# Where a hand-ordered attention and MoE kernel places its side work: sixteen pairs of take-outs moved from VectorE to ScalarE, and four lines of its order tables changed

## The chip, the cores and the metric

The kernel runs on one core of a Trainium2 chip. The time is device microseconds (us) for one launch, in fast runs. The engines of the core work side by side, each on its own list of instructions, and meet at semaphores: PE (TensorE, matmuls; PEld is its weight load), DVE (VectorE), ACT (ScalarE), POOL (GpSimd), SP (only DMA issues here). Half a per cent of the time is 8 us.

## The reference

Eight sequences of 512 tokens, 256 wide. A gated cross-attention with 16 heads of 16, then a gated block of causal self-attention and a mixture of eight experts:

```python
x = x + tanh(g_xattn) * attention(layernorm(x), ctx, ctx)          # "cross"
z = layernorm(x)
h = z + causal_attention(rope(rmsnorm(z, g1) @ wq), ..., wv) @ wo   # "own"
n = rmsnorm(h, g2)
topw, topi = top_k(softmax(n @ w_router), 2)                        # 2 of 8 experts, each 704 wide
y = h + sum over the two of topw * (silu(n @ wg) * (n @ wu)) @ wd
x = x + tanh(g_ffn) * y
```

All in float32, eight sequences (called batches, `b` = 0 to 7, `LAST` = 7).

## The kernel before, in words

The program has two blocks. The first (up to about 1084 us) does both attentions, the router, and for each token writes its normalised row into a list of its expert in memory (`scatter`). The second (from 1088 us) runs the experts over these lists; the change does not touch it. It starts when all of the first is done.

**The order of the first block.** It is written out by hand in tables of times. A step `i` (-1 to 7) has 8 stages `s`; a stage has 16 units, and unit `u` of the tables is `128 i + 16 s + n`. In each unit PE multiplies one score tile twice: once for the maximum over the keys (`max_ps`, lines 659 and 662, a ring of `MAX_RING` = 3 tiles in PSUM, read by DVE's TENSOR_REDUCE into `neg`, line 971), and once, one stage of heads later, transposed and with the negated maximum added as extra rows (`key_ps`, lines 676 and 679, two tiles, read by ACT's exponential into `probs`, line 867). PE's `pv_ps` (line 697) multiplies `probs` by the values.

**The way of a stage's maxima.** After the 16 maxima of a stage, POOL splits them into three bf16 parts (`split_neg`, `neg_parts`, lines 1308 to 1311); PE turns the parts early in the next stage (`neg_turn`, `turn_ps`, line 710); ACT copies the result (`neg_rows`, line 932) and sends it by DMA into `q_stack`. PE waits for POOL in `neg_turn`.

**The side work.** The rest is hung between the units. Each engine walks through the units and calls `extra(u)`, which looks whether one of its tables has an entry. PE transposes and projects rows into one PSUM tile called `aux` (line 729 for the transposes), used by eleven kinds of work in turn; whoever comes next waits until it is read (`aux_free`). The transposed rows of `xn` (table HN1_TURNS) and of the normalised `h` (HN2_TURNS) leave `aux` with a weight per partition: `take_out` on DVE, line 1077, two halves for each batch. Other transposes leave it on ACT (`evacuate`, line 873). X1_SUMS gives the units in which DVE adds the gated cross-attention to `x` (line 1131) and takes its statistics (BN_STATS, line 1135), in two halves.

**POOL's list** is `body`, stage by stage: rotations of q or k (`rotate`, L1318 to L1263), `x1_rows`, splits, then all but the last of the stage's weight pieces (`split_piece`: L1281, L1282, DMAs L1271 and L1285; PIECES_IN_STEP says how many each stage does, 64 in all), then `hn2_rows` (L1288, L1289, L1347: the normalised `h`, which PE's transposes of HN2_TURNS wait for), `base_rows` (L1354, L1355), `split_neg`, `values`, `scatter` (L1375 and four indirect DMAs L1377; SCATTER_STAGES), and the last piece. In stages 0 and 5 `hn2_rows` goes first (`soon`, line 1384). Of each eight pieces four are 704 columns wide, two 512 and two 256.

The tables and `body` are at lines 142 to 179 and 1381 to 1415, ACT's side work at line 879 and after, DVE's at 1079 and after.

Of the kernel before, what the change touches and what calls it, by code (L numbers as in the profile page):

```python
# [29 lines left out]
DC = D // P  # L30
# [99 lines left out]
def at(i, *units):  # L130

    return tuple(128 * i + u for u in units)


def stage(i, s):
# [8 lines left out]
C_TURNS = {1: at(-1, 26, 30), 2: at(-1, 66, 70), 3: at(0, 52, 56), **{b: at(b - 3, 26, 30) for b in range(4, B)}}  # L144
X1_SUMS = {b: at(b - 2, 118, 128) for b in BATCHES} | {0: at(-1, 112, 114), 1: at(0, 46, 48), LAST: at(LAST - 2, 112, 114)}
X1_ENDS = {b: at(b - 1, 4) for b in BATCHES} | {0: at(-1, 116), 1: at(0, 50), LAST: at(LAST - 2, 116)}
# [27 lines left out]
SCATTER_STAGES = {b: (stage(b + 2, 5), stage(b + 2, 6)) for b in BATCHES} | \  # L174
    {LAST - 4: (stage(LAST - 2, 2), stage(LAST - 2, 3)), LAST - 3: (stage(LAST - 1, 2), stage(LAST - 1, 4)),
     LAST - 2: (stage(LAST - 1, 7), stage(LAST, 0)), LAST - 1: (stage(LAST, 3), stage(LAST, 4)), LAST: (stage(LAST, 7),) * 2}
PIECES_IN_STEP = {-1: (0, 0, 1, 1, 1, 1, 1, 1), 0: (2, 0, 0, 0, 1, 2, 2, 2), LAST - 2: (0, 0, 2, 2, 0, 0, 2, 1),
                  LAST - 1: (2, 0, 0, 2, 1, 2, 2, 1), LAST: (0,) * 8}

# [92 lines left out]
def flamingo_block(nc, x, ctx, g_xattn, g_ffn, wq, wk, wv, wo, w_router, wg, wu, wd, g1, g2, out):  # L272
# [25 lines left out]
    with outer:  # L298
# [23 lines left out]
        with ExitStack() as st:  # L322
# [532 lines left out]
            def _(act):  # L855
# [19 lines left out]

                x_turns, c_turns, att_turns = (times(t) for t in (X_TURNS, C_TURNS, ATT_TURNS))
                hn1_rows, v_halves, h_squares, choices = times(HN1_ROWS, 2), times(V_HALVES), times(H_SQUARES, QT), times(CHOICES)

                def extra(u):
# [14 lines left out]
                    if u - 2 in c_turns:  # L894
                        b, c, _ = c_turns[u - 2]
                        act.wait_ge(m["c_parts"], b * 6)
                        evacuate("c", b, c, flat_k)
                    if u - 3 in v_halves:
                        b, c, _ = v_halves[u - 3]
                        values_read(act, "own", b)  # L900
                        aux_full(act, "v", b, c)
                        act.activation(v_of[value_tile("own", b)][:, 2 * c:2 * c + 2, :, 0:DH],
                                       aux[:, :].rearrange("p (t h d) -> p t h d", t=2, d=DH), ACT.Copy).then_inc(m["aux_free"], 1)
# [3 lines left out]
                    if u in h_squares:  # L907
                        b, _, t = h_squares[u]
                        if t == 0:
                            aux_free(act, "wo", b, DC - 1)  # L910
                            over(act, m["h_rstd"], b)
                        over(act, m["h_sq"], b * QT + t)
                        act.activation(sq[:, :], h[:, t, :], ACT.Square, accum_out=ss[:, t:t + 1]).then_inc(m["h_sq"], 1)
                    if u - 3 in choices and choices[u - 3][1] == 0:
                        b, _, _ = choices[u - 3]
                        act.wait_ge(m["gap_r"], b + 1)
                        act.activation(e_gap[:, :], gap[:, :], ACT.Exp).then_inc(m["gap_exp"], 1)
# [32 lines left out]
            def _(dve):  # L950
# [66 lines left out]
                q_halves, k_halves, x_stats, x1_ends = times(Q_HALVES), times(K_HALVES), times(X_STATS, QT + 1), times(X1_ENDS)  # L1017
                hn1_turns, hn2_turns = times(HN1_TURNS), times(HN2_TURNS)
                x1_sums, h_sums, choices, places = times(X1_SUMS, 2), times(H_SUMS), times(CHOICES), times(PLACES)

# [53 lines left out]

                def take_out(name, b, c, dst, scale):
                    aux_full(dve, name, b, c)
                    v.tensor_scalar(dst[:, c, :], aux[:, :], scale[:, c:c + 1], None, ALU.mult).then_inc(m["aux_free"], 1)

                def extra(u):
                    if u - 2 in hn1_turns:  # L1080
                        b, c, _ = hn1_turns[u - 2]
                        if b:
                            aux_full(dve, "v", b - 1, DC - 1)
                        take_out("hn1", b, c, hn1_t, g1_sb)
                    if u - 2 in hn2_turns:
                        b, c, _ = hn2_turns[u - 2]
                        take_out("hn2", b, c, hn2_t, g2_sb)
                    if u - 3 in q_halves:
# [140 lines left out]
            def _(pool):  # L1229
# [151 lines left out]
                def body(step):  # L1381
                    for s in range(8):
                        now = stage(step.i, s)
                        soon = s in (0, 5)
                        if soon:
                            for b, _ in due(HN2_STAGE, now):
                                hn2_rows(b)
                        for b, k in due(ROTATE_STAGES, now):
# [12 lines left out]
                        for n in pieces_in(now)[:-1]:  # L1401
                            split_piece(n)
                        if not soon:
                            for b, _ in due(HN2_STAGE, now):
                                hn2_rows(b)
                        for b, _ in due(BASE_STAGE, now):
# [295 lines left out]
```

## Time and profile before

| | us |
|---|---|
| median of 3 runs (lowest, highest) | 1591.73 (1591.48, 1598.66) |
| the execution that was profiled | 1598.66 |
| its span in the trace | 1596.1 |
| busy in the span: PE / PEld | 1441.4 (90%) / 883.4 (55%) |
| busy: DVE / ACT / POOL | 995.8 (62%) / 760.3 (48%) / 880.0 (55%) |
| mean granted clock of TensorE | 0.962 of full speed |

The profiled execution is the highest of the three, 6.9 us above the median. Busy shares are over the whole span, of which the second block, bound by PE, is a third; the first block has its own limits. In the rows further down the number in brackets is the idle time of the engine just before the instruction, and behind the arrow stands whose end released it.

### The profile page before, as it was taken

Reading aid. Unit: us, or ns where it says so; the run is one execution under the profiler, and the core shown is the slowest. Engines: PE = TensorE matmul, PEld = TensorE weight load, DVE = VectorE, ACT = ScalarE, POOL = GpSimd, SP = SyncE. Lnnn points to the kernel's source line nnn. Section 1 sums busy time; section 2 is a strip of 40 time slices with the busy share of each in tenths; the row PEclk is TensorE's granted clock in tenths of the full one; section 3 lists DMA queues with packets and bytes.
Section 4 is the critical chain, followed back from the end, with each engine's and each line's share of the span. In section 5 each row is a group of like instructions: output and inputs, shape, how many; then the busy total and the mean of one; then the engine's idle time right before and its main releaser. Section 6 shows DMA issues by size and latency. Waiting matters only on the chain. (4 is left out here: it accounts for less than half of the span.)

```text
span 1596.1 us, 31704 instructions
## 1 busy us (share of the span) xinstructions
PE 1441.4 (90%) x9439; PEld 883.4 (55%) x9439; DVE 995.8 (62%) x2360; ACT 760.3 (48%) x1749; POOL 880.0 (55%) x1146
## 2 busy tenths in 40 slices
PE   3999999999999999999999998843999999999997
PEld 1232334344444444444444454422999999999996
DVE  5788767667767766767866656331555555555554
ACT  1566665665665654665655455501333333333332
POOL 7475766974977976876878677441222222222222
PEclk9899999999999999999999999956999999999999
DMA  6665355564565564664554555226252553355221
GB/s 199 180 176 176 94 177 179 163 206 136 155 206 161 174 204 147 179 206 142 166 181 124 185 158 175 75 72 263 42 147 40 149 148 99 93 149 150 38 39 14
DMA packets 116519, 230.20 MB, mean 144 GB/s; under 512 B 20102, under 2 KB 82950, under 8 KB 114311
## 3 DMA queue, kind: packets, MB, share of 16 engines
q1 hardware_dynamic: 76690, 148.18, 31.0%
q0 software_dynamic: 26032, 69.82, 15.6%
q10 hardware_dynamic: 13636, 10.18, 2.4%
q8 instruction: 86, 1.41, 0.4%
q14 instruction: 75, 0.61, 0.1%
HBM read 135.10 MB, written 93.14 MB: 143 GB/s over the span
## 5 line engine op out<-in xcount | busy, mean ns | idle before, releaser
L971 DVE TENSOR_REDUCE neg<-max_ps 128x1 f32<-128x512 f32 (+3 forms) x864 | 543.1, 665 | 270.2 <-PE max_ps L662 168.8
L867 ACT ACTIVATE probs<-key_ps 128x512 f32<-128x512 f32 (+3 forms) x1024 | 497.0, 519 | 394.2 <-PE key_ps L676 190.7
L659 PE MATMUL max_ps<-k_stack,q_stack 96*128 96x512 bf16 (+3 forms) x1024 | 356.5, 352 | 32.9 <-DVE neg L971 17.6
L676 PE MATMUL key_ps<-q_stack,k_stack 99*128 99x512 bf16 (+3 forms) x1024 | 352.4, 345 | 24.9 <-ACT probs L867 15.8
L1510 POOL DMA_INDIRECT out<-part,whose x71 | 110.9, 1561 | 389.8 <-DVE part L1544 322.2
L1642 PE MATMUL up_ps<-weights,rows_t 128*128 x1278 | 292.4, 382 | 6.0 <-DMA weights<-w_split 5.0
L1642 PEld LDWEIGHTS up_ps<-weights,rows_t 128*128 128x128 f32 x1278 | 233.5, 190 | 44.4 <-issue 6.6
L659 PEld LDWEIGHTS max_ps<-k_stack,q_stack 96*128 96x128 bf16 x1024 | 101.1, 99 | 222.7 <-DVE neg L971 125.6
L676 PEld LDWEIGHTS key_ps<-q_stack,k_stack 99*128 99x128 bf16 x1024 | 100.7, 98 | 131.7 <-ACT probs L867 68.3
L1666 PE MATMUL y_ps<-weights,hidden_t 128*128 x1207 | 160.7, 287 | 1.4 <-DVE hidden_t L1564 1.4
L1666 PEld LDWEIGHTS y_ps<-weights,hidden_t 128*128 128x128 f32 x1207 | 147.7, 189 | 1.7 <-issue 1.7
L697 PE MATMUL pv_ps<-probs,v_cross 128*32 128x512 f32 (+3 forms) x1024 | 133.1, 591 | 3.4 <-ACT out_t L927 2.3
L1605 ACT ACTIVATE hidden_t<-hid_ps 128x512 fp32r<-128x512 f32 (+1 forms) x142 | 61.9, 488 | 134.3 <-PE hid_ps L1655 134.3
L1595 ACT ACTIVATE silu<-up_ps 128x512 f32<-128x512 f32 (+1 forms) x142 | 66.0, 465 | 111.9 <-PE up_ps L1642 111.9
L662 PE MATMUL max_ps<-squares_b 128*128 128x128 bf16 x512 | 113.8, 222 | 0.0
L679 PE MATMUL key_ps<-squares_b 128*128 128x128 bf16 x512 | 113.3, 222 | 0.0
L697 PE MATMUL pv_ps<-probs,v_own 128*32 128x512 f32 (+3 forms) x1024 | 105.6, 483 | 2.8 <-ACT out_t L927 1.8
L1308 POOL TENSOR_SCALAR neg_parts<-neg 128x16 bf16<-128x16 f32 x64 | 16.3, 255 | 163.3 <-DVE neg L971 154.2
L1554 DVE TENSOR_TENSOR hidden<-silu,up_ps 128x320 f32<-128x320 f32 x71 | 34.6, 488 | 100.7 <-ACT silu L1595 100.7
L1584 ACT ACTIVATE rows_t<-rows_ps,g_sb 128x128 fp32r<-128x128 f32 x142 | 44.3, 363 | 99.6 <-PE rows_ps L1619 99.6
L1282 POOL TENSOR_TENSOR w_parts<-w_in,w_parts 128x704 fp32r<-128x704 f32 (+2 forms) x64 | 86.1, 1346 | 5.4
L1564 DVE TENSOR_TENSOR hidden_t<-hid_ps,hidden_t 128x512 fp32r<-128x512 f32 x71 | 49.1, 692 | 45.7 <-ACT hidden_t L1605 45.7
(202 smaller groups left out, 1965.1 us busy)
## 6 DMA issues: line engine op xcount, KB each, us to landing
w_split<-w_parts POOLq DMA_DIRECT2D x32, 704.0 KB, 5.7
weights<-w_split SPq DMA_DIRECT2D x8, 2816.0 KB
weights<-w_split SPq DMA_DIRECT2D x8, 1280.0 KB
rows<-rows_in ACTq DMA_DIRECT2D x71, 129.0 KB, 2.1
w_split<-w_parts POOLq DMA_DIRECT2D x16, 512.0 KB, 3.8
kept_sb<-kept SPq DMA_DIRECT2D x16, 512.0 KB, 6.1
parts_cross_k<-parts_k SPq DMA_DIRECT2D x48, 128.0 KB
parts_cross_q<-parts_q SPq DMA_DIRECT2D x48, 128.0 KB
```

The source lines that it names most:

```text
L659: r = mm(ps[:, 0:keys], q_stack[g][0:KROWS, hd, qt * P:(qt + 1) * P], k_stack[g][0:KROWS, hd, 0:keys], start=True, stop=not own)
L662: r = mm(ps[:, qt * P:keys], ident_b, mask_qk, start=False, stop=True)
L676: r = mm(ps[:, q0:S], k_stack[g][0:KROWS + NEGROWS, hd, kt * P:(kt + 1) * P], q_stack[g][0:KROWS + NEGROWS, hd, q0:S], start=True, stop=no ...
L679: r = mm(ps[:, q0:q0 + P], ident_b, mask_kq, start=False, stop=True)
L697: mm(pv_ps[32 * hd:32 * hd + 32, q0:S], v_of[value_tile(which, b)][:, kt, g * HG + hd, :], probs[:, kt % 2, hd, q0:S], start=(kt == 0), st ...
L867: act.activation(probs[:, kt % 2, hd, q0:S], key_ps[j % 2][:, q0:S], ACT.Exp).then_inc(m["exp_done"], 1)
L971: v.tensor_reduce(neg[:, g % 2, hd - place_:hd + 1, qt], scores, op=ALU.max, axis=AX.X, negate=True).then_inc(m["max_red"], many)
L1282: chain.link(g_.tensor_tensor(low, whole, high, ALU.subtract))
L1510: g_.indirect_dma_start(out=out_rows, out_offset=bass.IndirectOffsetOnAxis(ap=whose[j % OWNERS][:, 0:1], axis=0), in_=part[j % OWNERS][:, ...
L1595: act.activation(silu[:, f0:f1], chunk(j, k)[:, 0:f1 - f0], ACT.Silu).then_inc(m["silu"], 1)
L1642: r = mm(ps, rows_t[:, a, c, :], weights[:, bass.ds(off + (w_ * WALL + c * 2 * F + n0), n1 - n0)], start=(c == 0 and (a, w_) == PASSES[0]) ...
L1666: r = mm(y_ps[:, 0:D], hidden_t[:, a, k, :], weights[:, bass.ds(off + (w_ * WALL + 2 * WG + k * D), D)], start=(k == 0 and (a, w_) == PASS ...
```

## The change

1. The take-outs of HN1_TURNS and HN2_TURNS (32 instructions) move from DVE to ACT, as `evacuate` calls in the same units.
2. X1_SUMS of the batches 2 to 6: the first half (one sum, one pair of statistics) goes from units 118 and 119 to 124 and 125 of step `b - 2`; the second stays at 128.
3. PIECES_IN_STEP: weight pieces move between stages. In step 0 the last stage has one less; in step 5 stages 2 and 6 have one less each and stage 4 has one more; in step 6 stage 3 has one more and stage 4 two more.
4. SCATTER_STAGES: the second scatter of batch 4 goes from stage 4 to 3 of step 6; the first of batch 6 from stage 3 to 4 of step 7, so that both follow each other.
5. `soon` is gone: `hn2_rows` now always stands behind the pieces and rotations of its stage.

```diff
-X1_SUMS = {b: at(b - 2, 118, 128) for b in BATCHES} | {0: at(-1, 112, 114), 1: at(0, 46, 48), LAST: at(LAST - 2, 112, 114)}
+X1_SUMS = {b: at(b - 2, 124, 128) for b in BATCHES} | {0: at(-1, 112, 114), 1: at(0, 46, 48), LAST: at(LAST - 2, 112, 114)}
 SCATTER_STAGES = {b: (stage(b + 2, 5), stage(b + 2, 6)) for b in BATCHES} | \
-    {LAST - 4: (stage(LAST - 2, 2), stage(LAST - 2, 3)), LAST - 3: (stage(LAST - 1, 2), stage(LAST - 1, 4)),
-     LAST - 2: (stage(LAST - 1, 7), stage(LAST, 0)), LAST - 1: (stage(LAST, 3), stage(LAST, 4)), LAST: (stage(LAST, 7),) * 2}
-PIECES_IN_STEP = {-1: (0, 0, 1, 1, 1, 1, 1, 1), 0: (2, 0, 0, 0, 1, 2, 2, 2), LAST - 2: (0, 0, 2, 2, 0, 0, 2, 1),
-                  LAST - 1: (2, 0, 0, 2, 1, 2, 2, 1), LAST: (0,) * 8}
+    {LAST - 4: (stage(LAST - 2, 2), stage(LAST - 2, 3)), LAST - 3: (stage(LAST - 1, 2), stage(LAST - 1, 3)),
+     LAST - 2: (stage(LAST - 1, 7), stage(LAST, 0)), LAST - 1: (stage(LAST, 4),) * 2, LAST: (stage(LAST, 7),) * 2}
+PIECES_IN_STEP = {-1: (0, 0, 1, 1, 1, 1, 1, 1), 0: (2, 0, 0, 0, 1, 2, 2, 1), LAST - 2: (0, 0, 1, 2, 1, 0, 1, 1),
+                  LAST - 1: (2, 0, 0, 3, 3, 2, 1, 1), LAST: (0,) * 8}
...
 # ACT, extra(u)
+                    if u - 2 in hn1_turns:
+                        b, c, _ = hn1_turns[u - 2]
+                        if b:
+                            aux_full(act, "v", b - 1, DC - 1)
+                        else:
+                            act.wait_ge(m["ld_const"], 16 * 4)
+                        evacuate("hn1", b, c, hn1_t, g1_sb)
...
+                    if u - 2 in hn2_turns:
+                        b, c, _ = hn2_turns[u - 2]
+                        evacuate("hn2", b, c, hn2_t, g2_sb)
...
 # DVE, extra(u)
-                def take_out(name, b, c, dst, scale):
-                    aux_full(dve, name, b, c)
-                    v.tensor_scalar(dst[:, c, :], aux[:, :], scale[:, c:c + 1], None, ALU.mult).then_inc(m["aux_free"], 1)
-
-                    if u - 2 in hn1_turns:
-                        b, c, _ = hn1_turns[u - 2]
-                        if b:
-                            aux_full(dve, "v", b - 1, DC - 1)
-                        take_out("hn1", b, c, hn1_t, g1_sb)
-                    if u - 2 in hn2_turns:
-                        b, c, _ = hn2_turns[u - 2]
-                        take_out("hn2", b, c, hn2_t, g2_sb)
...
 # POOL, body
-                        soon = s in (0, 5)
-                        if soon:
-                            for b, _ in due(HN2_STAGE, now):
-                                hn2_rows(b)
...
-                        if not soon:
-                            for b, _ in due(HN2_STAGE, now):
-                                hn2_rows(b)
+                        for b, _ in due(HN2_STAGE, now):
+                            hn2_rows(b)
```

**Three places, row by row.** The changed file is a few lines shorter above POOL's part and longer above DVE's, so the same instruction has a line number 3 lower on POOL and 10 higher (DVE's reduce, L981 for L971) or 3 lower (the sums, L1128 for L1131).

POOL, step 5, from the end of stage 4's `split_neg` into stage 5, before. `hn_0` is the normalised `h`, `turned_k` and `parts_k` belong to a rotation.

```order
L1311 TENSOR_TENSOR neg_parts<-neg_rest,neg_parts 128x16
L1288 TENSOR_SCALAR tmp_r<-ss 128x4
L1289 TENSOR_TENSOR r_h<-tmp_r,half 128x4
L1347 TENSOR_SCALAR hn_0<-h,r_h 128x256 x4
L1318 TENSOR_TENSOR turned_k<-turned_k,rope_sb 128x512
L1319 TENSOR_TENSOR turned_k<-turned_k,with_cos_k 128x512
L1253 TENSOR_SCALAR parts_k<-turned_k 128x512
L1255 TENSOR_TENSOR rest<-turned_k,parts_k 128x512
L1261 TENSOR_SCALAR parts_k<-rest 128x512
L1263 TENSOR_TENSOR parts_k<-rest,parts_k 128x512
L1354 TENSOR_SCALAR h<-h,gate 128x1024
L1355 TENSOR_TENSOR kept_sb<-h,kept_sb 128x1024
```

The same place in the changed kernel, from the end of a weight piece that now follows `split_neg`.

```order
L1268 DMA w_in<-in_L_ffn_wu 128x704
L1282 DMA w_split<-w_parts 256x1x704
L1315 TENSOR_TENSOR turned_k<-turned_k,rope_sb 128x512
L1316 TENSOR_TENSOR turned_k<-turned_k,with_cos_k 128x512
L1250 TENSOR_SCALAR parts_k<-turned_k 128x512
L1252 TENSOR_TENSOR rest<-turned_k,parts_k 128x512
L1258 TENSOR_SCALAR parts_k<-rest 128x512
L1260 TENSOR_TENSOR parts_k<-rest,parts_k 128x512
L1285 TENSOR_SCALAR tmp_r<-ss 128x4
L1286 TENSOR_TENSOR r_h<-tmp_r,half 128x4
L1344 TENSOR_SCALAR hn_0<-h,r_h 128x256 x4
L1351 TENSOR_SCALAR h<-h,gate 128x1024
```

`hn2_rows` stood right behind the split; now a 704 wide piece and a whole rotation stand ahead of it.

POOL, step 6, from the end of stage 3's `split_neg` to the end of stage 4's, before. `hn_1` is the normalised `h` of batch 5.

```order
L1311 TENSOR_TENSOR neg_parts<-neg_rest,neg_parts 128x16
L1281 TENSOR_SCALAR w_parts<-w_in 128x704
L1282 TENSOR_TENSOR w_parts<-w_in,w_parts 128x704
L1271 DMA w_in<-in_L_ffn_wu 128x704
L1285 DMA w_split<-w_parts 256x1x704
L1288 TENSOR_SCALAR tmp_r<-ss 128x4
L1289 TENSOR_TENSOR r_h<-tmp_r,half 128x4
L1347 TENSOR_SCALAR hn_1<-h,r_h 128x256 x4
L1308 TENSOR_SCALAR neg_parts<-neg 128x16
L1309 TENSOR_TENSOR neg_rest<-neg,neg_parts 128x16
L1310 TENSOR_SCALAR neg_parts<-neg_rest 128x16
L1311 TENSOR_TENSOR neg_parts<-neg_rest,neg_parts 128x16
```

The same place in the changed kernel, first its beginning (the scatter of batch 4 and the first two of three pieces):

```order
L1308 TENSOR_TENSOR neg_parts<-neg_rest,neg_parts 128x16
L1372 COPY hn_0<-weight 128x4
L1374 DMA rows_in<-hn_0,pos_i 34688x258 x4
L1278 TENSOR_SCALAR w_parts<-w_in 128x704
L1279 TENSOR_TENSOR w_parts<-w_in,w_parts 128x704
L1268 DMA w_in<-in_L_ffn_wu 128x704
L1282 DMA w_split<-w_parts 256x1x704
L1278 TENSOR_SCALAR w_parts<-w_in 128x704
L1279 TENSOR_TENSOR w_parts<-w_in,w_parts 128x704
L1268 DMA w_in<-in_L_ffn_wu 128x704
L1282 DMA w_split<-w_parts 256x1x704
```

A third piece, also 704 wide, then `hn2_rows` and stage 4's `split_neg` follow. Between the two splits stood one piece; now a scatter and three pieces do.

DVE, stage 7 of step 1 (the same in steps 0 to 4), before: the first sum and its statistics of the next batch.

```order
L1064 CAST pos_i<-pos_f 128x8
L971 TENSOR_REDUCE neg<-max_ps 128x4
L971 TENSOR_REDUCE neg<-max_ps 128x2
L1131 SCALAR_TENSOR_TENSOR x<-att_cross,gate,x 128x512
L1135 BN_STATS st<-x 128x6 x2
L971 TENSOR_REDUCE neg<-max_ps 128x2
L1008 TENSOR_TENSOR with_cos_k<-aux,rope_sb 128x512
L1010 STREAM_SHUFFLE turned_k<-aux 128x512
```

The changed kernel, a little later in the same stage (L1082 is the last instruction of the table work that stood at L1067 to L1073, behind the shuffle).

```order
L1082 TENSOR_SCALAR token<-token 128x4
L981 TENSOR_REDUCE neg<-max_ps 128x1 x2
L1128 SCALAR_TENSOR_TENSOR x<-att_cross,gate,x 128x512
L981 TENSOR_REDUCE neg<-max_ps 128x1
L1132 BN_STATS st<-x 128x6 x2
L996 RECIPROCAL recip<-turn_ps 128x16
L1001 TENSOR_TENSOR att_own<-turn_ps,recip 128x4x64
L981 TENSOR_REDUCE neg<-max_ps 128x1 x3
L1128 SCALAR_TENSOR_TENSOR x<-att_cross,gate,x 128x512
```

The first sum has gone behind the k half, its shuffle and the small table work, and now stands close to the second sum.

## Rows read from the trace of the kernel before

**Rows 1.** Waits, 40 to 1040 us: engine, line, whom for: total us, times, longest.
```profile
PEld max_ps L659 <- DVE neg L971: 120.7, 181, 1.9
PEld key_ps L676 <- ACT probs L867: 68.3, 169, 1.3
PEld turn_ps L710 <- POOL neg_parts L1311: 8.0, 5, 2.6
```
**Rows 2.** Windows: length, busy of PE, PEld, DVE, ACT, POOL, clock, DMA share, GB/s.
```profile
457.87:461.10 3.23, 2.79 (x23) 1.50 (x16) 1.73 (x3) 3.23 (x10) 3.12 (x6) 1.00 0.55 192
465.60:482.20 16.60, 15.81 (x103) 6.90 (x102) 10.49 (x21) 9.51 (x19) 14.92 (x23) 1.00 0.70 231
587.00:608.30 21.30, 18.73 (x103) 7.86 (x102) 10.76 (x21) 9.71 (x18) 17.79 (x24) 0.84 0.57 204
596.55:603.35 6.80, 6.46 (x25) 2.75 (x26) 1.79 (x4) 2.00 (x4) 6.05 (x7) 0.50 0.35 123
505.36:519.37 14.01, 12.33 (x100) 5.84 (x99) 13.77 (x35) 8.03 (x21) 8.77 (x14) 1.00 0.52 139
```
**Rows 3.** Timeline of POOL, step 5: start us, duration us, instruction, idle before.
```profile
845.45 0.22 POOL L1311 TENSOR_TENSOR neg_parts<-neg_rest,neg_parts 128x16 bf16<-128x16 f32 x1
...
849.00 1.27 POOL L1318 TENSOR_TENSOR turned_k<-turned_k,rope_sb 128x512 f32<-128x512 f32 x1
...
855.63 1.12 POOL L1354 TENSOR_SCALAR h<-h,gate 128x1024 f32<-128x1024 f32 x1
```
**Rows 4.** Timeline of PE, steps 5 and 6.
```profile
852.23 0.66 PE L729 MATMUL aux<-ident,hn 128*128 128x128 f32 x4
...
966.93 0.24 PE L710 MATMUL turn_ps<-squares_b,neg_parts 128*48 128x128 bf16 x1
...
984.81 0.24 PE L710 MATMUL turn_ps<-squares_b,neg_parts 128*48 128x128 bf16 x1 [2.26 <-POOL neg_parts L1311]
```
**Rows 5.** Timeline of POOL, step 6.
```profile
950.11 0.22 POOL L1311 TENSOR_TENSOR neg_parts<-neg_rest,neg_parts 128x16 bf16<-128x16 f32 x1
...
963.66 0.19 POOL L1375 COPY hn<-weight 128x4 f32<-128x4 f32 x1
966.28 1.13 POOL L1377 DMA_INDIRECT rows_in<-hn,pos_i  x1 [2.43 <-issue]
...
971.26 0.80 POOL L1281 TENSOR_SCALAR w_parts<-w_in 128x704 fp32r<-128x704 f32 x1
...
975.58 0.92 POOL L1281 TENSOR_SCALAR w_parts<-w_in 128x704 fp32r<-128x704 f32 x1
```
**Rows 6.** Timeline of POOL, step 7.
```profile
1056.17 0.18 POOL L1375 COPY hn<-weight 128x4 f32<-128x4 f32 x1
...
1061.56 1.12 POOL L1354 TENSOR_SCALAR h<-h,gate 128x1024 f32<-128x1024 f32 x1
...
1069.77 0.19 POOL L1375 COPY hn<-weight 128x4 f32<-128x4 f32 x1 [4.67 <-DVE token L1073]
...
1076.89 0.19 POOL L1375 COPY hn<-weight 128x4 f32<-128x4 f32 x1 [1.81 <-DMA rows_in<-hn,pos_i]
```
**Rows 7.** Timeline of DVE, step 1, stage 7.
```profile
501.89 0.69 DVE L971 TENSOR_REDUCE neg<-max_ps 128x2 f32<-128x512 f32 x1 [0.93 <-PE max_ps L662]
502.49 0.74 DVE L1131 SCALAR_TENSOR_TENSOR x<-att_cross,gate,x 128x512 f32<-128x512 f32 x1
503.27 0.75 DVE L1135 BATCH_NORM_STATS2 st<-x 128x6 f32<-128x256 f32 x2
504.75 0.69 DVE L971 TENSOR_REDUCE neg<-max_ps 128x2 f32<-128x512 f32 x1 [0.73 <-PE max_ps L662]
```
**Rows 8.** Timeline of PE, the same stage.
```profile
514.13 0.39 PE L659 MATMUL max_ps<-k_stack,q_stack 96*128 96x512 bf16 x1 [0.36 <-DVE neg L971]
```
**Rows 9.** One line's instructions: duration ns least, median, longest; first and last start.
```profile
L1077 DVE TENSOR_SCALAR hn_t<-aux,g_sb x16: 741/741/745, 141.1 to 894.9; 128x512 f32<-128x512 f32 x16
L873 ACT ACTIVATE own_t<-aux x16: 597/605/645, 315.2 to 1040.8; 128x512 f32<-128x512 f32 x16
```

More of the change, by code:

```diff
@@ L874, in evacuate @@
                         .then_inc(m["aux_free"], 1)
-                x_turns, c_turns, att_turns = (times(t) for t in (X_TURNS, C_TURNS, ATT_TURNS))
+                x_turns, c_turns, hn1_turns, att_turns, hn2_turns = (times(t) for t in (X_TURNS, C_TURNS, HN1_TURNS, ATT_TURNS, HN2_TURNS))
                 hn1_rows, v_halves, h_squares, choices = times(HN1_ROWS, 2), times(V_HALVES), times(H_SQUARES, QT), times(CHOICES)
@@ L1017, in _ @@
                 q_halves, k_halves, x_stats, x1_ends = times(Q_HALVES), times(K_HALVES), times(X_STATS, QT + 1), times(X1_ENDS)
-                hn1_turns, hn2_turns = times(HN1_TURNS), times(HN2_TURNS)
                 x1_sums, h_sums, choices, places = times(X1_SUMS, 2), times(H_SUMS), times(CHOICES), times(PLACES)
```

## The prediction, as it stood before the changed kernel was run

> **What bounds the kernel now.** I read the table of busy times first: PE is busy for 90% of the span, but its second block accounts for much of that, and the change touches the first block alone. So I read the list of waits between 40 and 1040 us next [rows 1]. In it PE's weight load waits 120.7 us for DVE's reduce (181 waits, the longest 1.9 us), 68.3 us for ACT's exponentials (longest 1.3), and only 8.0 us for POOL's split, but that in 5 waits of up to 2.6. The first two are the small change of a ring of three and a pair: PE runs ahead, stops, and is let go. The third is of another kind: PE stands still because POOL's list is late, and nothing in the block makes that up. Then I read windows by stage [rows 2]. An undisturbed stage of 16 units takes 16.60 us with PE busy 15.81, DVE 10.49, ACT 9.51 and POOL 14.92: PE sets the pace, POOL has 1.7 us to spare, DVE and ACT have 6 to 7. So the question for each edit is: does it take work from PE's pace, or does it make another engine late at a place where PE needs it?
>
> **1. `hn2_rows` in step 5 (pieces and `soon`).** Stage 4's split ends at 845.45 + 0.22 = 845.67 [rows 3]. Before, `hn2_rows` followed at once and ended at 849.00, 3.33 us later; PE's transposes of it began at 852.23 [rows 4], 3.2 us after it was ready, so this slack is all there is. Now a 704 wide piece stands ahead, 975.58 - 971.26 = 4.32 us [rows 5], and a rotation, 855.63 - 849.00 = 6.63 us [rows 3]. The rows are ready at 845.67 + 4.32 + 6.63 + 3.33 = 859.95, and PE, in order, waits from 852.23: 7.7 us. Behind the transposes stand all the score tiles, so ACT and DVE run dry with it. POOL itself then has only `base_rows` and the split before PE's next turn, which it makes easily, since PE is 7.7 later.
> What such a stop costs besides: in the stage 587.00:608.30 PE waited 2.2 us for POOL's split (one of the five waits [rows 1]), then ran 6.80 us at a granted clock of 0.50, the lower of its two levels, 1.2 GHz; the stage took 21.30 instead of 16.60, 4.7 more [rows 2]. 4.7 - 2.2 = 2.5 us is what the lower clock cost. I add 2.3 here: 10.0. Bounds: 5 (the tiles piled up ahead of the stop take some of it back) and 12.
> The Trainium skill (TensorE: Matmul & The Clock Gate, Terms) puts the penalty of a throttle at the throttled time times (1 - K/N). By that rule 6.80 us at half rate would be 3.4 us, not 2.5, as if PE had been the only limit in it, and each stop would be 0.9 us dearer; the row wins, because ACT and DVE gave part of the pace in that window.
>
> **2. Step 6, stages 3 and 4.** Stage 3's split ends at 950.11 + 0.22 = 950.33 [rows 5]. (The extra piece ahead of it costs nothing: two of 256 columns stand where one of 704 did.) Up to the next split come now a scatter, 1061.56 - 1056.17 = 5.4 us [rows 6], three pieces, 3 x 4.32 = 13.0, `hn2_rows` 3.3 and the split's four small instructions, 1.1: 973.1. Before, this split was done at 963.6, where the next scatter started (963.66), and PE took it at 966.93 without a wait [rows 4]. So PE stops for 973.1 - 966.93 = 6.2 us. A scatter can also take 971.26 - 963.66 = 7.6 us, with 2.43 us of issue time in it [rows 5]: then 8.4. What goes: the scatter and a piece no longer stand before the next split, so the 2.26 us wait at 984.81 [rows 4] vanishes (PE comes there at 982.55 + 6.2 = 988.7, POOL is done with a 704 and a 512 piece, `base_rows` and the split before 986.5) with its own slow clock. Two stops of the same kind, clock and all, 6.2 against 2.26: +3.9, and I take 4.2 for the chance of the longer scatter. Bounds 1 and 6.5.
>
> **3. The tail.** In step 7 `hn2_rows` of the last batch ends at 1056.17 [rows 6], bound by ACT's squares, as before. Now both scatters of batch 6 stand behind it: 5.4, the landing of the first that the second's copy waits for, 1.81, 5.4 again, and `base_rows`, (1069.77 - 4.67) - 1061.56 = 3.5. That ends at 1072.3; the last batch's first scatter started at 1069.77, after an idle time of 4.67 waiting for DVE's table, and starts now at 1072.3: +2.5. It ends the block, and nothing in the second block can start before. I take 2.7 with the landing of rows; bounds 0 (if the landing is hidden, no more than the idle time is used up) and 5.
>
> **4. X1_SUMS.** One sum and a pair of statistics are 0.74 + 0.75 = 1.5 us of DVE. At their old place DVE was idle for 0.93 us just before and 0.73 just after, and waited for PE [rows 7], so they cost PE nothing. At the new place, some six units on, DVE is busy for 13.77 of 14.01 us, and PE waits for it (the window 505.36:519.37 [rows 2]; 0.36 us at 514.13 [rows 8]). What is added there is added to PE's time as long as DVE is the limit. In 5 steps 5 x 1.5 = 7.3; bounds 0 and 7.3. The nearest rows speak for the upper end; DVE caught up at the end of the window, so I take 6.
>
> **5. The take-outs.** 32 of 0.741 us leave DVE, 32 of about 0.605 go to ACT [rows 9]. In the stages where they lie DVE has 6 us to spare, and none of the waits for DVE that I looked at in stages 4 and 5 is near one: I take -1, with -28 x 0.744 = -20.8 as the far end (all but the last batch's four on PE's path, at DVE's price). On ACT each delays an exponential by its own length if ACT is full there: 457.87:461.10 shows ACT busy 3.23 of 3.23 us, with squares of `h` between the exponentials, in the stage where `hn2` is turned [rows 2]. Four of those steps at 0.5 us, and 24 others at nearly nothing: +3; bounds 0 and 28 x 0.605 = 16.9.
>
> **6. The other pieces.** A piece shifted by one stage in the remaining steps lies in POOL's spare time (1.7 us a stage on average, and the stages differ); where a 512 wide one takes the place of a 256 wide before `x1_rows` I take 1 us. Bounds 0 and 3.
>
> **The sum.** 10.0 + 4.2 + 2.7 + 6 + 3 - 1 + 1 = 25.9 us. Against the profiled execution, 1598.66, that is 1624.6; that execution lies 6.9 above the median of the runs shown, so of the median, 1591.73, it is 1617.6. **I forecast 1617 us, +1.6%.** Half a per cent, 8 us, is about what a measurement of this kernel can tell from no change.
>
> **The rivals.**
> - *The sums are free.* If the last third of DVE's busy window has slack, term 4 is 0: 1611. For it: by 516 us PE runs without gaps. Against: the waits at 514.13 and before. 15%.
> - *POOL is hidden.* If PE at steps 5 and 6 does not in fact wait (POOL runs ahead of the schedule because the pieces it lost in step 5 left it early, or PE arrives later), terms 1 and 2 are 0: 1591.7 + 11.7 = 1603. Against: the split whose end I start from waits for DVE's maxima, not for POOL's earlier work, so POOL cannot be earlier. 12%. With the sums free as well it would be 1597, within half a per cent.
> - *ACT becomes the limit.* Each take-out on ACT holds back the exponentials by 0.6 us and the key tiles behind them: 16.9 instead of 3, 1631. For it: 68.3 us of waits for ACT already [rows 1]. Against: ACT is busy for 9.51 of 16.60 us. 10%.
> - *DVE's relief decides* (the other side: faster). PE waits for DVE for 120.7 us, the largest wait of all. If each take-out that leaves DVE shortens one of those waits by its full 0.744 us, -20.8 stands instead of -1, and lets the sums at their new place be hidden too: 1617 - 19.8 - 6 = 1591, and if ACT's cost is 0, 1588. It decides from the point where 23 of the 28 count in full. Against: the waits for DVE lie in the stages with own heads and table work, not where the take-outs are. 5%.
> - The forecast itself, 58%; its own range is 1611 to 1625.
>
> The range reaches from the hidden POOL to the ACT case without its far end: 1602 to 1629. Faster 0.05, from the relief; the same 0.06, from a hidden POOL with free sums; slower 0.89.
>
> **What would show it.** In the changed profile: a wait of 7 to 8 us of PE for the transposes of `hn` near 852 us plus what has been added by then, released by POOL's L1344, with about 7 us of half clock behind it; a wait of 6 to 8 us in `neg_turn` in stage 5 of step 6 released by L1308, and none one stage later; the idle time of 4.67 us before the last batch's first scatter gone, and the second block starting as much later as the whole; five stages 7, in steps 0 to 4, longer by 1 to 1.5 us with more waiting of `max_ps` for DVE. If the waits of `max_ps` for DVE over 40 to 1040 us fall by 10 us or more, term 5 was wrong; if the two POOL waits are under 3 us each, terms 1 and 2 were. The second block must keep its length; were it to change, my premise would be wrong.

## The result, and the profile after

| | before | changed |
|---|---|---|
| median, us (lowest to highest) | 1593.13 (1591.48 to 1598.66, 4 runs) | 1619.89 (1614.07 to 1621.90, 4 runs) |
| ratio of changed to before | | 1.0155, 95% interval 1.0119 to 1.0193 |
| profiled execution / its span | 1598.66 / 1596.1 | 1617.12 / 1614.5 |

The changed kernel is slower by 1.6%: 24.7 us by the ratio (interval 19.0 to 30.7), 26.8 by the medians, where 25.9 were forecast. The whole came out as forecast; two of the six terms did not, and their errors cancel. The two profiled executions lie only 18.5 us apart, since the one of the kernel before is the highest of its four; its trace has stretches at a lower clock that other executions of the same instructions lack, so a difference of a us or two between two traces need not come from the edit. Ratios below are against the kernel before, run beside it; 0.1% is 1.6 us.

The page of the changed kernel, busy time by engine, and the list of waits between 40 and 1040 us (line numbers are those of the changed file):

```profile
PE 1441.7 (89%) x9439; PEld 885.6 (55%) x9439; DVE 978.8 (61%) x2328; ACT 776.8 (48%) x1781; POOL 879.8 (54%) x1146
...
PEld max_ps L659 <- DVE neg L981: 110.9, 171, 1.7
...
PE turn_ps L710 <- POOL neg_parts L1308: 12.1, 5, 10.2
PEld aux L729 <- POOL hn L1344: 9.8, 2, 8.4
```

PE does the same work, and the second block kept its length. The waits for DVE, 120.7 us before [rows 1], fell by 9.8 though the kernel got slower: DVE and PE meet at other places, and the list's total does not say what a wait costs. New are one wait of 10 us for POOL's split and one of 7 to 8 for POOL's `hn`.

PE's timeline at the three kinds of stop, in steps 2, 5 and 6 of the changed kernel:

```profile
512.59 0.58 PE L659 MATMUL max_ps<-k_stack,q_stack 96*128 96x512 bf16 x1 [1.53 <-DVE neg L981]
...
862.10 1.11 PE L729 MATMUL aux<-ident,hn 128*128 128x128 f32 x4 [7.45 <-POOL hn L1344]
...
987.15 0.30 PE L710 MATMUL turn_ps<-squares_b,neg_parts 128*48 128x128 bf16 x1 [10.19 <-POOL neg_parts L1308]
```

And its windows: stage 7 of step 2 and the stage behind it; stage 5 alone and stages 5 to 7 of step 5; stages 5 and 6 and stage 6 alone of step 6. Columns as in the windows before; the tenth number is the clock.

```profile
497.80:513.70 15.90, 13.38 (x105) 6.44 (x103) 12.32 (x34) 7.21 (x18) 8.29 (x13) 0.96 0.49 151
513.70:528.30 14.60, 14.30 (x95) 6.81 (x93) 12.04 (x25) 8.47 (x21) 12.51 (x21) 0.81 0.46 131
839.50:866.29 26.79, 18.20 (x99) 8.04 (x99) 9.66 (x19) 11.31 (x27) 24.51 (x32) 0.83 0.34 100
839.50:897.30 57.80, 47.52 (x356) 24.83 (x356) 31.96 (x86) 27.63 (x69) 41.66 (x58) 0.91 0.38 110
972.00:1009.40 37.40, 25.86 (x244) 14.68 (x242) 16.75 (x50) 15.23 (x39) 26.23 (x37) 0.86 0.69 229
995.80:1009.42 13.62, 12.58 (x132) 7.69 (x131) 8.96 (x38) 7.10 (x20) 6.68 (x10) 1.00 0.84 255
```

The same stages before:

```profile
498.40:512.30 13.90, 12.73 (x105) 6.20 (x103) 11.77 (x33) 7.10 (x18) 7.55 (x13) 1.00 0.51 152
512.30:525.30 13.00, 12.06 (x94) 5.70 (x93) 12.18 (x26) 8.38 (x20) 11.14 (x19) 1.00 0.61 174
836.90:854.61 17.71, 16.23 (x99) 6.97 (x99) 9.72 (x21) 10.77 (x26) 16.16 (x23) 1.00 0.35 91
836.90:887.30 50.40, 46.58 (x352) 24.27 (x351) 34.54 (x89) 26.50 (x67) 41.50 (x58) 0.97 0.43 118
962.10:993.40 31.30, 27.28 (x243) 15.06 (x240) 19.03 (x53) 14.28 (x37) 23.76 (x31) 0.89 0.65 207
973.90:993.40 19.50, 15.79 (x134) 8.53 (x132) 11.36 (x39) 7.30 (x19) 16.28 (x20) 0.82 0.81 264
```

The windows of step 5 differ by 7.4 us, those of step 6 by 6.1, and this one pair of stages by 3.6. In step 5 the kernel before has a stretch at a lower clock, from PE's turn in stage 6 to that in stage 7, that comes and goes without the change: of the nine experiments that leave step 5's tables and POOL's order there alone, it is 1.8 us shorter in seven and as long in two (8 and 12). The stretch in the kernel before, then in experiment 2:

```profile
862.38:878.70 16.32, 14.49 (x125) 7.97 (x124) 15.13 (x45) 7.21 (x20) 12.90 (x17) 0.90 0.58 157
...
870.79:885.31 14.52, 13.10 (x125) 7.43 (x123) 13.91 (x45) 7.22 (x20) 12.43 (x17) 1.00 0.52 162
```

Against an execution without it step 5 is longer by about 9.2 us.

### The profile page after: what moved, and what is told of

The parts are those of the page before. It is cut to its first block and busy times, and to the rows that moved or that the text cites. A ratio compares the mean times of both kernels' runs of the same rounds, so it can differ in the third digit from the quotient of the medians.

```text
span 1614.5 us, 31714 instructions
## 1 busy us (share of the span) xinstructions
PE 1441.7 (89%) x9439; PEld 885.6 (55%) x9439; DVE 978.8 (61%) x2328; ACT 776.8 (48%) x1781; POOL 879.8 (54%) x1146
## 5 line engine op out<-in xcount | busy, mean ns | idle before, releaser
L981 DVE TENSOR_REDUCE neg<-max_ps 128x1 f32<-128x512 f32 (+3 forms) x864 | 544.1, 666 | 304.3 <-PE max_ps L662 197.5
L1305 POOL TENSOR_SCALAR neg_parts<-neg 128x16 bf16<-128x16 f32 x64 | 16.2, 253 | 180.4 <-DVE neg L981 155.0
```

The costliest lines, as they stand in the source:

```text
L981: v.tensor_reduce(neg[:, g % 2, hd - place_:hd + 1, qt], scores, op=ALU.max, axis=AX.X, negate=True).then_inc(m["max_red"], many)
```

## Experiments

Each was timed in five rounds beside the kernel before. Single-part kernels start from the kernel before, unless told otherwise.

**1. The take-outs alone**: edit 1, nothing else.

```diff
+                    if u - 2 in hn1_turns:  # on ACT, and off DVE; hn2_turns likewise
...
+                        evacuate("hn1", b, c, hn1_t, g1_sb)
```

> The kernel before with edit 1 alone: the 32 take-outs on ScalarE, all tables as before. My sum (terms 5): +2 us against before (ACT +3, DVE -1), which is within noise. Rival, DVE's relief: -5 us or more, since in the changed kernel the stages with take-outs that carry no other edit came out a little shorter. Rival, ACT the limit: +10 us or more.

Measured: 1.0003 (0.9986 to 1.0020), so 0.5 us, with an interval from -2.2 to +3.2. Stages 5 and 6 of step 2 in it:

```profile
460.10:477.14 17.04, 16.19 (x108) 6.98 (x109) 9.78 (x19) 10.50 (x21) 15.36 (x23) 1.00 0.65 229
477.10:492.98 15.88, 15.01 (x136) 8.46 (x135) 9.54 (x34) 7.22 (x20) 11.92 (x16) 1.00 0.46 150
```

The first was 16.60 us long before, with ACT busy 9.51 [rows 2], and stage 6 was 16.2: together 32.9 us against 32.8. From PE's turn in stage 5 to the one in stage 7 both kernels take 31.0 us, so no more than the cut between the two windows has moved. Neither rival, relief (-5 or more) or ACT as the limit (+10 or more), holds. Whether the two sides are both near nothing or pay each other off was not tried apart.

**2. The first sum alone**, and **3. with the second sum moved on as well**.

```diff
-X1_SUMS = {b: at(b - 2, 118, 128) for b in BATCHES} | ...
+X1_SUMS = {b: at(b - 2, 124, 128) for b in BATCHES} | ...   # experiment 2; in 3: at(b - 2, 124, 130)
```

> The kernel before with edit 2 alone: the first sum of batches 2 to 6 at units 124 and 125. The stages 7 and 0 that follow it came out longer by 1.9 to 3.5 us each in the changed kernel, 13 us in all. If that is this edit: +10 to +14 us against before, with a wait of PE for DVE of about 1.5 us in each and in some a half clock behind it. By my sum +6. If another edit makes it (pieces, take-outs on ACT): 0 to +3.

> The kernel before with the first sum of batches 2 to 6 at 124, 125 as in the changed kernel, and the second at 130, 131 in place of 128, 129. If the cost of the move is DVE's backlog over the whole of stage 7 and the start of stage 0, the second sum's place changes little: +10 to +13 us against before, as with the first sum moved alone. If it is two lumps of 1.5 us too close to each other, that spreading them heals: +3 to +6.

Measured: 1.0079 (1.0051 to 1.0107), 12.6 us, and for the other 1.0069 (1.0043 to 1.0094), 11.0 us. Experiment 2, stage 7 of step 2 with the one behind it, the same pair one step on, and PE's wait in the first:

```profile
500.30:515.79 15.49, 12.93 (x106) 6.24 (x104) 11.91 (x33) 7.11 (x18) 7.54 (x13) 1.00 0.48 148
515.80:528.82 13.02, 12.08 (x94) 5.70 (x93) 12.20 (x26) 8.39 (x20) 11.15 (x19) 1.00 0.51 157
628.10:643.55 15.45, 12.93 (x105) 6.22 (x103) 11.84 (x33) 7.11 (x18) 7.52 (x13) 1.00 0.55 157
643.60:657.24 13.64, 13.32 (x94) 6.45 (x93) 12.23 (x26) 8.34 (x21) 11.84 (x20) 0.87 0.54 152
...
515.14 0.38 PE L659 MATMUL max_ps<-k_stack,q_stack 96*128 96x512 bf16 x1 [1.53 <-DVE neg L971]
```

Stage 7 takes 15.5 us instead of 13.9: the full 1.5 of the moved instructions. The stage behind it is sometimes as before (13.02) and sometimes at a lower clock (0.87, 13.64; in the changed kernel also 0.81, 14.60). So the edit costs 5 x 1.5 to 1.6 and, in some places, up to 1.9 more at a lower clock: from PE's turn in stage 7 to its next, over the five steps, 8.9 us in this trace and 13.1 in the changed kernel's. The 12.6 of the ratio (interval 8.1 to 17.0) holds both. Two more units between the sums heal nothing, so that the two lumps are too close is ruled out; what is left is backlog, and experiment 10 takes it away.

**4. Step 5 alone.**

```diff
-                        soon = s in (0, 5)
...
-... LAST - 2: (0, 0, 2, 2, 0, 0, 2, 1),
+... LAST - 2: (0, 0, 2, 1, 1, 0, 2, 1),
```

> The kernel before with the step 5 part alone: hn2_rows behind the rotation, and one piece of step 5 moved from stage 3 to stage 4, the total of the step kept. By my sum PE waits 7.5 us for the normalised rows near 852 us and runs some us at half clock: +7 to +10 us. Rival, the later stages give it back (the stage after it is 2 us shorter in the changed kernel): +5 or less.

Measured: 1.0073 (1.0051 to 1.0096), 11.6 us (interval 8.1 to 15.3). PE's wait in it, and stage 5:

```profile
856.22 1.12 PE L729 MATMUL aux<-ident,hn 128*128 128x128 f32 x4 [7.62 <-POOL hn L1347]
...
833.40:860.03 26.63, 17.89 (x99) 7.93 (x99) 10.16 (x21) 10.85 (x26) 24.48 (x30) 0.84 0.32 97
```

The wait is the forecast's own, 7.62 us; the stage is 8.9 us longer than before (17.71).

**5. The rotation alone ahead of `hn2_rows`**: the changed kernel, with step 5's piece out of the way.

```diff
-... LAST - 2: (0, 0, 1, 2, 1, 0, 1, 1),
+... LAST - 2: (0, 0, 1, 3, 0, 0, 1, 1),
```

> The changed kernel with the piece of step 5's stage 4 back in stage 3, so that only the rotation stands ahead of hn2_rows. If PE's wait is the sum of what stands ahead, it falls from 7.5 us by the piece's 4.3 to about 3.2, with the half clock behind it still there: 4 to 5 us faster than the changed kernel, about +22 against before. If the clock comes back too, 7 us faster.

Measured: 1.0145 (1.0112 to 1.0179) against before. That is 1.6 us under the changed kernel by the ratios (1.0155) and 5.6 by the medians (1614.28), and the intervals overlap: the times do not settle it, the trace does.

```profile
858.30 1.11 PE L729 MATMUL aux<-ident,hn 128*128 128x128 f32 x4 [3.26 <-POOL hn L1344]
...
839.80:862.38 22.58, 18.19 (x99) 8.05 (x99) 9.71 (x20) 11.31 (x27) 20.75 (x27) 0.88 0.28 71
```

The wait fell by 4.19 us, a piece is 4.3, and the stage fell by as much, 26.79 to 22.58: PE's busy time is 18.2 in both, so behind a stop of 3.3 us the lower clock cost as much here as behind one of 7.5.

**6. Step 6 undone in the changed kernel.**

```diff
-... LAST - 1: (2, 0, 0, 3, 3, 2, 1, 1)
+... LAST - 1: (2, 0, 0, 2, 1, 2, 2, 3)
-... LAST - 3: (stage(LAST - 1, 2), stage(LAST - 1, 3)),
+... LAST - 3: (stage(LAST - 1, 2), stage(LAST - 1, 4)),
```

> The changed kernel with step 6 as before (pieces 2,0,0,2,1,2,2 and the three that are over in the last stage; the second scatter of batch 4 back in stage 4). If the stop of 10.2 us in step 6 is from these two tables alone, it is gone, the wait of 2.3 us one stage later is back, and the kernel is 4 to 6 us faster than the changed one, so +20 to +23 against before. If the stop were a late result of step 5, it stays, and so do the 26 us.

Measured: 1.0144 (1.0121 to 1.0167), 1.8 us under the changed kernel by the ratios and 5.4 by the medians (1614.51), again with intervals that overlap. Its stages 5 and 6 and its wait:

```profile
971.50:983.58 12.08, 11.77 (x112) 6.57 (x109) 7.66 (x14) 7.93 (x21) 7.58 (x12) 1.00 0.43 111
983.50:1003.42 19.92, 16.27 (x132) 9.48 (x131) 10.56 (x38) 7.57 (x20) 17.43 (x20) 0.74 0.86 278
...
993.82 0.30 PE L710 MATMUL turn_ps<-squares_b,neg_parts 128*48 128x128 bf16 x1 [2.87 <-POOL neg_parts L1308]
```

32.0 us together against 37.4, so 5.4 less: the stop of 10.2 is gone and the old one is back. The stop is the two tables' own.

**7. All pieces one place later.**

```diff
-... 0: (2, 0, 0, 0, 1, 2, 2, 2), ... LAST - 1: (2, 0, 0, 2, 1, 2, 2, 1)
+... 0: (2, 0, 0, 0, 1, 2, 2, 1), ... LAST - 1: (2, 0, 0, 2, 1, 2, 2, 2)
```

> The kernel before with one weight piece less in the last stage of step 0 and one more in the last stage of step 6: all pieces between come one place later, as in the changed kernel. In every profile with the old order POOL has a gap of 2.04 us at one DMA issue of a piece ahead of the split in step 3, PE stops for 2.2 us there and runs at half clock; in the changed kernel the gap stands behind the split. If the shift is what moved it: -4 to -5 us against before, the stage 587 to 608 shorter by 4.5 us. If the gap comes where it likes: 0, and by my sum's term 6 +1.

Measured: 0.9962 (0.9941 to 0.9982), 6.1 us faster (interval 2.9 to 9.4). Stage 5 of step 3, and PE's turn and POOL's gap in it:

```profile
586.80:603.25 16.45, 15.84 (x103) 6.93 (x102) 10.54 (x21) 9.44 (x19) 13.38 (x20) 1.00 0.66 227
...
594.76 0.24 PE L710 MATMUL turn_ps<-squares_b,neg_parts 128*48 128x128 bf16 x1 [0.26 <-POOL neg_parts L1311]
...
599.23 0.80 POOL L1271 DMA_DIRECT2D w_in<-in_L_ffn_wd  x1 [2.00 <-issue]
```

The same stage before took 21.30 us [rows 2]. Its gap, in POOL's timeline of the kernel before:

```profile
590.91 0.79 POOL L1271 DMA_DIRECT2D w_in<-in_L_ffn_wd  x1 [2.04 <-issue]
```

It stands at the same load, the first of `wd` in step 3, but this load now comes behind the split (593.61) and not ahead of it. All eight profiles with the old order of pieces have the gap of 2.04 ahead of the split, all six with the shifted order have one of 1.99 or 2.00 behind it. Counted in the timelines, this load is POOL's 79th DMA issue in all fourteen.

What the gap costs PE varies. Below are the stretches from PE's turn in stage 5 of step 3 to its next: before, behind a wait of 2.2 us; in experiment 10, with the old order, behind its wait; and in experiment 7, with none.

```profile
596.89:615.58 18.69, 18.26 (x117) 9.03 (x117) 9.34 (x30) 8.55 (x17) 15.87 (x20) 0.83 0.47 145
...
592.98 0.24 PE L710 MATMUL turn_ps<-squares_b,neg_parts 128*48 128x128 bf16 x1 [2.22 <-POOL neg_parts L1311]
...
592.98:608.69 15.71, 15.28 (x118) 8.05 (x118) 9.12 (x30) 8.35 (x17) 13.99 (x18) 1.00 0.53 159
...
594.76:610.47 15.71, 15.28 (x117) 8.05 (x118) 11.13 (x33) 8.69 (x18) 12.90 (x15) 1.00 0.59 196
```

In the eight profiles with the stop this stretch takes 18.6 to 18.7 us in five, 17.3 and 17.0 in two, and 15.7 in experiment 10; in the six without it, 15.7 each time. So the shift gives back 2.0 us of waiting always and 0 to 3.0 of lower clock, 2.2 in the mean. The rest of the 6.1 was not located; the interval holds 4.2.

**8. Both scatters of batch 6 in stage 4 of step 7.**

```diff
-... LAST - 1: (stage(LAST, 3), stage(LAST, 4)), ...
+... LAST - 1: (stage(LAST, 4),) * 2, ...
```

> The kernel before with both scatters of batch 6 in stage 4 of step 7. By my sum +2.7 us: the idle time of 4.7 us before the last batch's first scatter is gone and this scatter starts 2.5 us later. Rival, the tail has slack (the scatters' landing): 0.

Measured: 1.0016 (0.9996 to 1.0036), 2.5 us, not clear of zero by time alone. POOL's timeline in it:

```profile
1049.52 0.19 POOL L1375 COPY hn<-weight 128x4 f32<-128x4 f32 x1
...
1065.95 0.19 POOL L1375 COPY hn<-weight 128x4 f32<-128x4 f32 x1 [0.29 <-DVE token L1073]
...
1074.33 0.19 POOL L1375 COPY hn<-weight 128x4 f32<-128x4 f32 x1 [2.72 <-DMA rows_in<-hn,pos_i]
```

From `hn2_rows`' end to the last batch's first scatter it is 16.4 us, before 1069.77 - 1056.17 = 13.6 [rows 6], 2.8 more; the idle time of 4.67 is down to 0.29. The landing before the second scatter takes 2.72 instead of 1.81; in traces that leave the tail alone it takes 1.8 to 2.6.

**9. A piece from stage 4 to 3 of step 6.**

```diff
-... LAST - 1: (2, 0, 0, 2, 1, 2, 2, 1)
+... LAST - 1: (2, 0, 0, 3, 0, 2, 2, 1)
```

> The kernel before with one weight piece of step 6 moved from stage 4 to stage 3. POOL has 2.6 us of idle time before stage 3's split and 4.3 before the normalised rows, and is 2.3 us late one stage on. If PE's stop of 2.3 us and its half clock behind are due to this piece: -3 to -5 us. If the piece makes stage 3's split late instead (1.8 us later than now): 0 or slower.

Measured: 0.9984 (0.9968 to 0.9999), 2.5 us faster. Stages 5 and 6 of step 6, and PE's turn that waited 2.26 us [rows 4]:

```profile
959.20:986.63 27.43, 25.78 (x243) 14.64 (x240) 18.47 (x53) 14.17 (x37) 19.77 (x27) 0.94 0.70 213
...
979.40 0.24 PE L710 MATMUL turn_ps<-squares_b,neg_parts 128*48 128x128 bf16 x1
```

The wait is gone, the two stages take 27.4 us instead of 31.3, and stage 3's split was early enough for a piece. But two things left the stretch ahead of this turn, and the run does not part them: the piece, 4.3 us, and a second gap at a DMA issue. Before, a gap of 2.43 us stood there inside the scatter [rows 5]; now it stands in the moved piece, ahead of the split of stage 4:

```profile
953.89 0.77 POOL L1271 DMA_DIRECT2D w_in<-in_L_ffn_wd  x1 [2.27 <-issue]
```

Either alone is longer than the wait of 2.26. This gap is POOL's 155th DMA issue in eleven profiles, and its 154th in three (experiments 7, 11 and 12), on whatever stands there: a scatter's issue, a load or a store. So it goes by the count of issues, within one, and not by the load.

**10. Both sums ahead of DVE's full stretch.**

```diff
-X1_SUMS = {b: at(b - 2, 118, 128) for b in BATCHES} | ...
+X1_SUMS = {b: at(b - 2, 112, 118) for b in BATCHES} | ...
```

> The kernel before with the X1 sums of batches 2 to 6 at units 112 and 118 in place of 118 and 128: both halves ahead of DVE's full stretch. If the cost of the move in the changed kernel is added to a full stretch, taking the second half out of it as well gives back up to 1.5 us in each of 5 steps: -3 to -7 us. If DVE is just as full at unit 112 (the places of the router's table lie there): 0 or slower.

Measured: 0.9972 (0.9954 to 0.9991), 4.5 us faster. Stage 7 of step 2 and the stage behind it:

```profile
495.60:509.51 13.91, 12.76 (x105) 6.22 (x103) 13.28 (x36) 7.11 (x18) 8.20 (x13) 1.00 0.51 151
509.50:521.39 11.89, 11.59 (x94) 5.84 (x93) 10.71 (x23) 8.08 (x20) 10.03 (x18) 1.00 0.64 191
```

Stage 7 is as long as before, with 1.5 us more on DVE; the next is shorter by 1.1. From PE's turn in stage 7 to its next, the five steps are shorter by 0.7 to 1.1 us each, 4.9 in all. It is experiment 2 the other way round.

**11 and 12. Together**: take-outs on ACT, the shifted pieces and the early piece of step 6; then with the sums of experiment 10.

```diff
-... 0: (2, 0, 0, 0, 1, 2, 2, 2), ... LAST - 1: (2, 0, 0, 2, 1, 2, 2, 1)
+... 0: (2, 0, 0, 0, 1, 2, 2, 1), ... LAST - 1: (2, 0, 0, 3, 0, 2, 2, 2)
```

> The kernel before with the take-outs on ScalarE, the pieces shifted by one place as in e9, and the piece of e8 in stage 3 of step 6. By the single runs 0 - 6 - 2 = -8 us against before. If the take-outs' side on DVE only shows once POOL's stops are gone: -10 or more. If gains overlap: -6.

> The kernel of e10 with the sums at 112 and 118. If e7's edit gives 3 to 7 us by itself, this is that much below e10, so -11 to -15 us against before; otherwise the same as e10.

Measured: 0.9963 (0.9945 to 0.9980), 5.9 us faster, and 0.9941 (0.9918 to 0.9965), 9.4 us faster, median 1583.10. The second beats both kernels. The parts alone would make 12.6 by their middle values (6.1 + 2.5 + 4.5 - 0.5); the interval, 5.6 to 13.1, holds that, so whether the gains overlap stays open.

## Why the prediction was right, and where it was wrong

| term | forecast, us | measured, us | from |
|---|---|---|---|
| 1 step 5 | +10.0 | +11.6; about +9.2 in the changed kernel's trace | experiment 4; windows |
| 2 step 6 | +4.2 | +5.4 to 6.1 | windows against experiment 6's and before's |
| 3 tail | +2.7 | +2.5 | experiment 8 |
| 4 sums | +6 | +12.6 | experiment 2 |
| 5 take-outs | +2 | +0.5 | experiment 1 |
| 6 other pieces | +1 | -6.1 | experiment 7 |
| sum | +25.9 | +26.5 (step 6 at 5.4) | |

The five terms measured by a run of their own have intervals of 2.7 to 4.5 us either way, so that they add up to the whole within 2 us is partly chance.

**Term 1** was right to 0.3 us in the wait: 7.7 forecast, 7.45 and 7.62 seen, and 3.26 with one of its two summands taken out. Counting what stands ahead of the awaited work on POOL's list, from the last point at which POOL itself waits for others, gave the stop.

**Term 2** named the right stop, but 6.2 us was 10.2. The step that failed is the sum 3 x 4.32 for three pieces: it took each as if alone. POOL's timeline in the changed kernel shows what came between them:

```profile
970.62 0.62 POOL L1268 DMA_DIRECT2D w_in<-in_L_ffn_wu  x1 [2.25 <-issue]
...
978.38 0.77 POOL L1278 TENSOR_SCALAR w_parts<-w_in 128x704 fp32r<-128x704 f32 x1 [2.19 <-DMA w_split<-w_parts]
```

The second is a piece waiting until an earlier one's store has left its buffer, since pieces now follow each other without other work between. The first is the second gap of experiment 9, at POOL's 155th DMA issue here too; before, its 2.43 us stood inside the scatter [rows 5], and the forecast had it only as a chance of a longer scatter. Less the 0.3 us that stands ahead of every such load, the two make 4.1, the 4.0 that were missing. The stop grew by 7.9 us (10.19 for 2.26), where 3.9 were forecast, but the two stages by 6.1 alone. The forecast let the lower clocks of the old and the new stop cancel, and they did not: with the same work PE is busy for 25.86 us of the two stages, before 27.28. Stage 6, at 0.82 before, runs at 1.00. So two errors of term 2 partly cancel as well.

**Term 3** was right: 1072.3 was worked out for 1069.77, and the trace shows 2.8 us. What limits next is DVE's table as much as POOL's list (a wait of 0.29 for it is left).

**Term 4** was right in its mechanism and too small: 6 us where 12.6 were measured (interval 8.1 to 17). I took less than the full 1.5 us of each step because DVE caught up at the end of the window; the traces show the full length in each of the five, 1.5 to 2.2 us in experiment 2's. (The window and rows 7 and 8 lie in stage 7 of step 2, though rows 7 say step 1.) And I let its bound end at 7.3 (5 x 1.5 is 7.5), with no half clock behind a wait of 1.5 us, having seen it only behind those of 2.2 and more; the changed kernel has it in some of the stages behind.

**Term 5** was right that neither side decides. The rival that counted DVE's relief in full would have been wrong by some 20 us although its wait is the largest of the list. The sign that I named against this term, a fall of these waits by 10 us or more, was badly chosen: they fell by 9.8 in the changed kernel, by 3.6 with the take-outs alone, and by 7.7 in experiment 4, where nothing on DVE is changed:

```profile
PEld max_ps L659 <- DVE neg L971: 113.0, 178, 1.5
```

**Term 6** had the wrong sign. I used the 4.7 us of the slow stage to price a half clock, and did not ask why POOL was late there and whether the change moved it. It did: the piece taken from step 0's last stage shifts all later ones by a place, and this took the gap of 2.04 us from ahead of a split to behind it. The 6.1 us that the shift gives, where +1 was forecast, are 7.1 too many in the sum, and term 4 lacked 6.6; the two cancel, so the whole was right by more luck than its six terms deserve.

**The clock** was priced at 2.3 us behind the stop of step 5. There the trace comes near: PE's busy time in stage 5 went from 16.23 us before to 18.20, the window's clock from 1.00 to 0.83, and the stage grew by 9.1 with a wait of 7.45, so 1.6 to 2.0 is left for the clock. I expected about 7 us of half clock behind the stop. The windows of the stop and of what follows show 6 us at a mean of 0.55, so about 5.4; the clock had fallen within the stop already (0.67), where PE stands still anyway:

```profile
854.65:862.10 7.45, 0.01 (x1) 0.00 (x0) 0.25 (x1) 0.00 (x0) 6.77 (x11) 0.67 0.11 45
862.10:868.10 6.00, 6.00 (x27) 2.81 (x28) 1.38 (x2) 2.75 (x5) 5.54 (x8) 0.55 0.24 58
```

As a fixed price of a stop it fails: 2.2 us in step 3 cost between 0 and 3.0 us of clock (experiment 7). The Trainium skill's rule for it (TensorE: Matmul & The Clock Gate, Terms: throttled time times 1 - K/N) would put 3.4 on the 6.80 us spell of the kernel before [rows 2]; from turn to turn that stretch takes 18.69 us, and 15.71 without the spell, so 3.0, between the row's 2.5 and the rule. My reason for going below the rule, that ACT and DVE gave part of the pace in that window, is not in the row: PE was busy 6.46 of its 6.80 us, DVE 1.79 and ACT 2.00. The 2.5 came out low because the whole wait of 2.2 us was taken off, of which 0.26 stays without the gap, and because a stage of step 2 (16.60 us) stood for the undisturbed one (16.45).

## What to carry to other kernels

Where one engine works through a hand-ordered list that others wait for, price a move by the list: from the last point at which that engine waits, add up everything ahead of the awaited item, and compare with the time at which it is needed. Work moved into a stretch where the bound engine already waits costs its full length and sometimes a slower clock behind it, and moving it ahead of the stretch gives it back. A table that counts pieces shifts everything after it; look what the trace shows at the places that the shift moves, before calling it free. A gap that goes by the count of DMA issues stays at its count while the work around it moves.

## What the runs showed of the hardware

- Two gaps at DMA issues of POOL with no waiter or buffer behind them that the profile shows, in all fourteen profiles: 1.99 to 2.04 us at its 79th issue, and 1.32 to 2.43 us at its 155th (eleven profiles) or 154th (three). The second stands on an indirect issue, a load or a store, whichever comes then. What they are was not tried.
- A half clock behind a wait of 1.53 us: in experiment 2 the stage behind kept its full clock in step 3 (1.00) and lost it in step 4 (0.87) with the same instructions and the same wait of the same stage before.
- A longer stop need not be followed by it either. Behind 2.22 us the clock stayed at 1.00 in experiment 10, where five profiles fell to 0.82 or 0.83. In experiment 1's trace it stayed at 1.00 behind 3.27 us in stage 6 of step 6, where the kernel before fell to 0.88 behind 2.26:

```profile
976.51 0.24 PE L710 MATMUL turn_ps<-squares_b,neg_parts 128*48 128x128 bf16 x1 [3.27 <-POOL neg_parts L1308]
...
976.51:989.98 13.47, 11.93 (x124) 6.93 (x124) 9.16 (x26) 7.02 (x18) 8.93 (x15) 1.00 0.67 226
```

- Behind a stop of 3.3 us and one of 7.5 in step 5 the half clock cost the same: PE's busy time in the stage was 18.19 and 18.20 us.
